# Scan by halves of the key channels, layer norms read from PSUM, out projection by channels

**Trace summary.** How to read it: one execution, slowest core, us unless ns; L and a number is a source line. 1 busy time by engine, 2 the same in 40 slices (tenths; PEclk the granted TensorE clock), 3 DMA queues, 4 the chain that set the end, 5 groups by cost and what they waited for, 6 DMA issues and landing times.

```text
span 152.2 us, 2777 instructions; the slowest of 8 cores (150.3 to 152.2 us)
## 1 busy us (share of the span) xinstructions
PE 144.5 (95%) x1055; PEld 118.7 (78%) x1055; DVE 100.9 (66%) x248; ACT 76.6 (50%) x194; POOL 31.6 (21%) x53
## 2 busy tenths in 40 slices
PE   7999999999989999999999799999899999999992
PEld 7589888687767788898977699999559356888881
DVE  4494963688695185966665664458999994347813
ACT  3142812785575478977765983171300942009510
POOL 1000000000640000000002004900998779000000
PEclk9999888899999999999999999999999999999999
DMA  5999999999996099999999500000000000000001
GB/s 161 239 296 306 334 326 377 329 336 249 334 336 263 15 269 299 308 323 329 323 349 351 196 2 0 4 2 0 0 4 0 0 0 0 4 0 0 0 0 54
DMA packets 4884, 25.57 MB, mean 168 GB/s; under 512 B 659, under 2 KB 987, under 8 KB 2440
## 3 DMA queue, kind: packets, MB, share of 16 engines
q1 hardware_dynamic: 4870, 25.40, 51.3%
q10 hardware_dynamic: 2, 0.00, 0.0%
HBM read 25.20 MB, written 0.20 MB: 167 GB/s over the span
## 4 chain that ended last, share of the span: by engine, by line
PE 77%; DVE 14%; ACT 5%; issue 2%; POOL 0%; DVEq 0%; ACTq 0%; POOLq 0%
PE PS L555 9%; PE PS L389 7%; PE PS L612 7%; PE PS L368 6%; PE PS L370 6%; PE PS L369 6%; DVE arena L1167 4%; PE PS L375 4%; PE PS L460 3%; PE PS L663 3%; DVE arena L1161 3%; PE PS L427 3%; PE PS L752 3%; PE PS L672 3%; PE PS L595 2%; PE PS L497 2%
## 5 line engine op out<-in xcount | busy, mean ns | idle before, releaser
L555 PEld LDWEIGHTS PS<-arena 128*128 128x128 f32 x128 | 16.3, 191 | 1.7 <-issue 0.4
L1286 POOL TENSOR_TENSOR arena<-arena 128x400 f32<-128x400 f32 x15 | 15.3, 1041 | 10.1 <-ACT arena L933 7.3
L555 PE MATMUL PS<-arena 128*128 128x100 f32 x128 | 16.2, 273 | 0.2 <-DVE arena L1072 0.2
L612 PE MATMUL PS<-arena 128*128 128x100 f32 x128 | 15.9, 275 | 0.3 <-POOL arena L1273 0.3
L612 PEld LDWEIGHTS PS<-arena 128*128 128x128 f32 x128 | 15.5, 192 | 0.7 <-issue 0.6
L1167 DVE TENSOR_TENSOR_SCAN arena<-PS,arena 128x400 f32<-128x400 f32 x16 | 15.5, 976 | 0.0
L375 PEld LDWEIGHTS PS<-arena 128*128 128x128 f32 x92 | 12.9, 211 | 2.7 <-issue 1.3
L375 PE MATMUL PS<-arena 128*128 128x128 f32 x92 | 13.7, 297 | 1.0 <-POOL arena L1238 1.0
L803 ACT ACTIVATE arena<-arena 100x461 f32<-100x461 f32 x16 | 10.7, 673 | 4.7 <-DVE arena L1017 4.7
L1085 DVE TENSOR_TENSOR down_w_lo<-arena,down_w_hi 128x512 fp32r<-128x512 f32 x16 | 11.0, 687 | 0.5 <-ACT down_w_hi L858 0.4
L1246 POOL TENSOR_TENSOR arena<-arena 100x512 f32<-100x512 f32 x2 | 2.5, 1280 | 38.1 <-DMA arena<-in_mlp_b 38.1
(11 more groups left out here) (192 smaller groups left out, 315.3 us busy)
## 6 DMA issues: line engine op xcount, KB each, us to landing
arena<-in_up_w SPq DMA_DIRECT2D x4, 1024.0 KB, 19.7
arena<-in_down_w SPq DMA_DIRECT2D x4, 1024.0 KB, 18.5
arena<-in_hk SPq DMA_DIRECT2D x4, 488.0 KB, 6.8
arena<-in_mix_w SPq DMA_DIRECT2D x1, 1280.0 KB, 7.7
arena<-in_v_w SPq DMA_DIRECT2D x1, 1024.0 KB, 10.8
arena<-in_q_w SPq DMA_DIRECT2D x2, 512.0 KB, 12.3
arena<-in_out_w SPq DMA_DIRECT2D x1, 1024.0 KB, 10.6
arena<-in_Wv SPq DMA_DIRECT2D x1, 1024.0 KB, 11.1
```

What stands on the lines that cost most here:

```text
L555: mm = pe.matmul(PS[:, UP_BANKS + j % 4, 0:T], up_w[:, j // UP_TILES, k, (j % UP_TILES) * P:(j % UP_TILES + 1) * P], normed[:, k, :], star ...
L612: mm = pe.matmul(PS[:, PROJ_BANK[f], m * T:(m + 1) * T], l1_w[name][:, k, m * P:(m + 1) * P], xf[f][:, k, :], start=(k == 0), stop=(k == K ...
L1286: pool.tensor_tensor(Z[:, t, :, :], Z[:, t, :, :], r32, ALU.mult).then_inc(p_pool, 1)
```

**Old kernel.**

| | before |
| --- | --- |
| median time of 2 runs | 153.86 us |
| the profiled execution's own time, and span of its slowest core | 154.45 us, 152.2 us |
| PE busy | 144.5 us (95%), 1055 instructions |
| DVE busy | 100.9 us (66%), 248 instructions |
| ACT busy | 76.6 us (50%), 194 instructions |
| POOL busy | 31.6 us (21%), 53 instructions |
| chain that ended last, by engine | PE 77%, DVE 14%, ACT 5% |
| mean granted clock, by core | 0.981 to 0.987 |

**Task.**

```python
# layer 0: attention, out projection, RMS norm, MLP
attn_out = attn_out @ out_w + out_b + residual
var = jnp.mean(jnp.square(attn_out), axis=-1, keepdims=True)
out = attn_out * jax.lax.rsqrt(var + EPS) * postnorm_w
x = jax.nn.gelu(out @ mlp_w1 + mlp_b1) @ mlp_w2 + mlp_b2 + residual
# layer 1: layer norm, token shift, five mixes, recurrence
xa = _ln(x, ln1_w, ln1_b)
sx = jnp.concatenate([state[:, i0 + 1][:, None], xa[:, :-1]], axis=1) - xa
t = jnp.tanh((xa + sx * maa_x) @ maa_w1).reshape(B, L, 5, -1)
m = jnp.einsum('blfd,fdc->blfc', t, maa_w2)      # mw, mk, mv, mr, mg
xw = xa + sx * (maa_w + mw)                      # xk, xv, xr, xg alike
w = jnp.exp(-jnp.exp(time_decay + jnp.tanh(xw @ decay_w1) @ decay_w2))
r, k, v, g = xr @ Wr.T, xk @ Wk.T, xv @ Wv.T, silu(xg @ Wg.T)
def step(s, inp):
    k_l, v_l, w_l, r_l = inp
    a = k_l[..., :, None] * v_l[..., None, :]
    out = jnp.einsum('bhs,bhst->bht', r_l, faaaa * a + s)
    return (a + w_l[..., None] * s, out)
_, outs = jax.lax.scan(step, s0, seq)
x = x + (group_norm(outs) * gn_w + gn_b) * g @ Wo.T
# then ln2, token shift, rr = sigmoid(xr2 @ fWr.T), kk = relu(xk2 @ fWk.T)^2
x = x + rr * (kk @ fWv.T)
```

**Modification.**

- The state is cut by half of the key tiles as well: 16 units, each of two value channels and two of the four key tiles. The first eight need only key, value and decay tiles 0 and 1; the other projections move between the spreads, and all collections behind the last spread. A spread is now four products of 200 columns.
- The out projection puts channels on partitions, so the transposes of the residual go; the mean square comes from a product with a matrix of ones.
- The residuals enter the banks of the MLP's and of the time-mixing's last product by a product with the identity. The layer norms read their statistics and values from these banks, and keep a copy afterwards. The MLP's last product is cut into two halves of 256 columns and runs four tiles behind.
- ScalarE's table loads behind the roots of the layer norms move behind the affine steps that follow them.
- Of the gate's bias, tiles 0 and 1 are still projected by themselves; tiles 2 and 3 are added to the gated value by VectorE.

```diff
-                for half in range(2):
-                    mm = pe.matmul(PS[0:T, OUT_BANKS + half, 0:HC], attn[:, k, :], out_w[:, k, half * HC:(half + 1) * HC],
+                for m in range(KT):
+                    mm = pe.matmul(PS[:, OUT_BANKS + m, 0:T], out_w[:, k, m * P:(m + 1) * P], attn[:, k, :],
                                    start=(k == 0), stop=(k == KT - 1))
...
+            def turn_normed(n):
                 for m in range(KT):
+                    if m % 2 == 0:
+                        pe.wait_ge(scaled, 2 * n + m // 2 + 1)
                     pe.transpose(PS[:, TURN_BANKS[m], 0:T], xn_ln[0:T, m * P:(m + 1) * P], ident[0:T, 0:T]).then_inc(ln_full, 1)
...
-            keep_warm(3, 7, ident)
-            for m in range(KT):
-                pe.wait_ge(res_done, m // 2 + 1)
-                pe.transpose(PS[:, RES_BANKS[m], 0:T], res1[0:T, m * P:(m + 1) * P], ident[0:T, 0:T]).then_inc(rn_full, 1)
+            def mlp_residual(half):
+                pe.matmul(PS[0:T, DOWN_BANKS[half], 0:HC], ident[0:T, 0:T], xb_mlp[0:T, half * HC:(half + 1) * HC],
+                          start=True, stop=False)
+            pe.wait_ge(xb_done, 1)
+            mlp_residual(0)
...
+                for half, b in enumerate(DOWN_BANKS):
+                    mm = split_product(PS[0:T, b, 0:HC], [x[:, k, :] for x in hid2],
+                                       [w[:, half * HC:(half + 1) * HC] for w in down2[k % RING]], False, k == MT - 1)
+                    if k == MT - 1:
+                        mm.then_inc(down_full, 1)
+                if k < MT - 1:
+                    mm.then_inc(down_step_done, 1)
...
-                    pe.wait_ge(rms_spread, 1)
-                    pe.transpose(PS[:, RES_BANKS[0], 0:T], rms_wide[0:T, :], ident[0:T, 0:T]).then_inc(rms_turned, 1)
-                if j >= 3:
-                    down_step(j - 3)
+                    pe.wait_ge(start_set, 6)
+                    for k in range(KT):
+                        pe.wait_ge(sq_done, k + 1)
+                        mm = pe.matmul(PS[:, RMS_BANK, 0:T], ones_sq, res_sq[:, k, :], start=(k == 0), stop=(k == KT - 1))
+                    mm.then_inc(rms_full, 1)
+                    mlp_residual(1)
+                if j >= 4:
+                    down_step(j - 4)
...
+            down_step(MT - 4)
             down_step(MT - 3)
...
+            def spread(n):
...
+                for i in range(2):
+                    for part in (1, 0):
+                        mm = pe.matmul(PS[:, VB_BANKS[n % len(VB_BANKS)], i * (N // 2):(i + 1) * (N // 2)], pick[:, t + i, :],
+                                       flat(v2[part][:, 2 * h:2 * h + 2, :]), start=(part == 1), stop=(part == 0))
+                mm.then_inc(vb_full, 1)
...
+            def collect(n):
...
+                for t in (2 * (n % UNITS), 2 * (n % UNITS) + 1):
+                    j, i = t % VQ, t // VQ
+                    pe.matmul(PS[j * DH:(j + 1) * DH, Y_BANK, h * (N // 2):(h + 1) * (N // 2)], gather[:, i, :],
+                              flat(Z[:, h * RS + t, :, :]), start=(i == 0), stop=(i == RS // VQ - 1)).then_inc(y_full, 1)
+            def project_residual():
+                pe.wait_ge(x1_done, 2)
+                pe.wait_ge(g_done, 1)
+                pe.wait_ge(bonus_done, 1)
+                for half, b in enumerate(WO_BANKS):
+                    pe.matmul(PS[0:T, b, 0:HC], ident[0:T, 0:T], x1[0:T, half * HC:(half + 1) * HC], start=True, stop=False)
...
-            pe.wait_ge(mix_tanh, 2)
-            project(VAL, "Wv")
...
             for k in range(KT):
                 mm = pe.matmul(PS[0:DEC, DEC1_BANK, 0:T], dec_w1[:, k, :], xf[W][:, k, :], start=(k == 0), stop=(k == KT - 1))
...
-            project(KEY, "Wk", (0, 1))
...
+            project(VAL, "Wv", (0, 1), v_tiles)
             pe.wait_ge(dec_tanh, 1)
             for m in range(KT):
                 mm = pe.matmul(PS[:, DEC2_BANK, m * T:(m + 1) * T], dec_w2[:, m * P:(m + 1) * P], dec_t, start=True, stop=True)
             mm.then_inc(dec2_full, 1)
-            project(KEY, "Wk", (2, 3))
...
+            project(KEY, "Wk", (0, 1), k_tiles)
             spread(0)
             spread(1)
-            project(REC, "Wr", (0, 1))
+            mix_first(1)
             spread(2)
-            project(REC, "Wr", (2,))
+            mix_product(REC)
             spread(3)
-            project(REC, "Wr", (3,))
+            project(VAL, "Wv", (2,), v_tiles)
             spread(4)
-            mix_product(GATE)
+            project(VAL, "Wv", (3,), v_tiles)
+            project(REC, "Wr", (0,), r_tiles)
             spread(5)
+            project(REC, "Wr", (1,), r_tiles)
             spread(6)
             spread(7)
+            pe.wait_ge(v_kept, 2)
+            project(KEY, "Wk", (2, 3), k_tiles)
             spread(8)
-            collect(0)
+            pe.wait_ge(lerp_done, LERP_ORDER.index(REC) + 1)
+            mix_product(GATE)
             spread(9)
-            collect(1)
+            pe.wait_ge(rk_done, 1)
+            project(REC, "Wr", (2,), r_tiles)
+            project(REC, "Wr", (3,), r_tiles)
             spread(10)
-            for m in range(KT):
-                project(GATE, "Wg", (m,))
-                spread(11 + m)
-            collect(2)
-            collect(3)
-            pe.wait_ge(rk_done, 1)
-            pe.wait_ge(lerp_done, GATE + 1)
+            project(GATE, "Wg", (0,), g_tiles)
+            spread(11)
+            project(GATE, "Wg", (1,), g_tiles)
+            spread(12)
+            project(GATE, "Wg", (2,), g_tiles)
+            spread(13)
+            project(GATE, "Wg", (3,), g_tiles)
+            spread(14)
+            pe.wait_ge(rk_done, 2)
             pe.matmul(PS[:, RK_BANK, 0:N], const("rk_sum"), flat(rk), start=True, stop=True).then_inc(rk_full, 1)
             spread(15)
-            collect(4)
-            for t in range(5, 9):
-                collect(t)
-            project_gate_bias(0)
-            project_gate_bias(1)
-            for t in range(9, RS):
-                collect(t)
-                if t == 10:
-                    project_gate_bias(2)
-            keep_warm(2, 7, ident)
+            for n in range(13):
+                collect(n)
+            project_residual()
+            collect(13)
+            project_gate_bias(0, 0)
+            collect(14)
+            collect(15)
+            project_gate_bias(0, 1)
             for half in range(2):
                 pe.wait_ge(y_done, half + 1)
                 pe.matmul(PS[:, CENTER_BANKS[half], 0:N // 2], const("gn_center"), flat(y[:, 2 * half:2 * half + 2, :]),
                           start=True, stop=True).then_inc(c_full, 1)
-            keep_warm(2, 3, ident)
+            project_gate_bias(1, 0)
             for m in range(KT):
...
-            pe.wait_ge(scaled, 2)
-            turn_normed()
-            keep_warm(3, 0, ident)
+            keep_warm(9, 7, ident)
+            turn_normed(1)
+            keep_warm(3, 3, ident)
...
+            for m in range(KT):
+                act.wait_ge(res_done, m + 1)
+                act.activation(res_sq[:, m, :], res[:, m, :], ACT.Square).then_inc(sq_done, 1)
+            act.wait_ge(rms_full, 1)
+            act.activation(rms_T, PS[:, RMS_BANK, 0:T], ACT.Sqrt, scale=1.0 / C, bias=eps[:, 0:1]).then_inc(rms_root, 1)
...
-            def layer_norm(n, b, following, mixes):
+            def layer_norm(n, b, mixes):
                 act.wait_ge(ln_var, n + 1)
                 act.activation(rstd[0:T, :], mean_var[0:T, 1:2], ACT.Sqrt, bias=eps[0:T, 1:2]).then_inc(ln_root, 1)
-                load_table(following)
...
+            def decays(h):
+                act.copy(bank(W_BANKS[h])[:, :, 0:1],
+                         act_spare[:, 0:1].rearrange("p (a b) -> p a b", b=1).to_broadcast([P, KT, 1])).then_inc(w_done, 1)
+                act.activation(bank(W_BANKS[h]).rearrange("p (i m) t -> p i m t", i=2)[:, :, :, 1:T],
+                               w_exp[:, 2 * h:2 * h + 2, 0:T - 1].rearrange("p (o m) t -> p o m t", o=1).to_broadcast(
+                                   [P, 2, KT // 2, T - 1]), ACT.Exp, scale=-1.0).then_inc(w_done, 1)
...
             act.wait_ge(dec_exp, KT)
-            act.activation(bank(W_BANK)[:, :, 1:T], w_exp[:, :, 0:T - 1], ACT.Exp, scale=-1.0).then_inc(w_done, 1)
-            act.wait_ge(proj_full, 2 * KT)
-            act.copy(k32, bank(PROJ_BANK[KEY])).then_inc(k_kept, 1)
...
-            act.wait_ge(proj_full, 3 * KT)
-            act.copy(r32, bank(PROJ_BANK[REC])).then_inc(r_kept, 1)
-            act.wait_ge(proj_full, 4 * KT)
-            act.activation(gate, bank(PROJ_BANK[GATE]), ACT.Silu).then_inc(g_done, 1)
+            decays(0)
+            keep(k_tiles, KEY, k32, 0, k_kept)
+            act.wait_ge(v_lo, 1)
+            keep(v_tiles, VAL, v32, 0, v_kept)
+            factors(1)
+            weigh_keys(0)
+            act.wait_ge(k_kept, 1)
+            act.wait_ge(ku_done, 2)
+            decays(1)
```

(120 more changed lines are left out.)

289 lines of the change are left out of this document (135 added, 154 removed).

**Estimate beforehand.** The prediction took TensorE to bound the stage where most of the change acts. 153.9 - 3 (scan) - 1.2 (second norm) - 0.3 (gate bias in the tail) gave near 149.4 us, range 145.5 to 155.0.

**Effect.** The edit saved 3.1% of the run time.

The change took the kernel from 153.95 us to 149.15 us (medians of 8 and 9 runs), a ratio of 0.9692 with a 95% interval of 0.9672 to 0.9713. In the profiled executions the slowest core's span fell from 152.2 to 147.0 us.

A forecast was written before the change was run, and what follows sets the result against it.

The forecast's parts named there:

- The rival cause, cheaper collections: Scan, follow-up runs' rival: collections in a run won its time; old kernel with all behind the spreads 1.5 to 2.5 us faster.
- The first outer product comes near 96 us: Start of the scan: TensorE puts off about 8 us of projections and mixing, so VectorE's first outer product comes near 96 us.
- About 3 us less at the last collection: End of the scan: TensorE's idle share between 103.9 and 116.4 us is recovered, about 3 us.
- The sum of TensorE's work hardly falls: TensorE's work: two gate-bias steps of about 1 us each go; a residual product and finer spreads come.
- Some of it lost where gate tiles wait for GpSimd: Scan: part of the 3 us gain is lost where gate tiles wait for GpSimd; no size given.
- Each layer norm loses the addition, half of the statistics and the table load; about 1.2 us on the second: Layer norms: addition 0.69, statistics 0.75 for two, load 1.28 us go, copies return some; second norm gains about 1.2 us.
- 0.3 us by the gate bias in the tail: Tail of the kernel: the gate-bias change saves 0.3 us.
- The MLP gains about 1 us at its start and returns it: MLP: about 1 us gained at its start, returned in the RMS and residual products.
- A rounded product of 200 columns may not keep the pace: Spreads: rounded 200-column products run at 353 ns, a spread of four takes over 1 us, kernel about 163 us; slower: chance 0.21.

**Why the prediction was right, and where it was not.**

The forecast was 149.4 us and the kernel took 149.15. That the number is so close is in part luck, as two of its terms were off in opposite directions: 3 us forecast up to the end of the scan where 4.7 were measured, and 1.5 us behind it where 0.4 were.

**Main cause.** The scan starts earlier, and it is VectorE's work from end to end: before the change VectorE was busy for 24.02 of the 24.80 us, after it for 24.95 of 26.00. With the state cut by halves of the key tiles, VectorE's first outer product starts at 95.33 us instead of 101.55. The stretch of projections ahead of it fell from 15.3 to 11.0 us; the other 1.7 of the 6.2 us were there when the stretch began, 0.5 from the MLP and 1.2 from the first layer norm. The scan itself grew from 24.8 to 26.0 us, so 4.8 us were left at VectorE's last product of the scan. The second layer norm added 0.4, which makes 5.2 at the end. With the first outer product moved back by 4.7 us in the changed kernel, and TensorE kept busy, 1.8 us were lost, at a granted clock of 0.825, where VectorE could win back 2.7 us because it waited less for spreads. Two cores that kept a clock of 0.99 in that run were about 3 us slower than the changed kernel's at full clock. The rival cause, cheaper collections, is smaller: with all collections moved behind the last spread in the kernel before, cores at full clock were 0.7 us faster, of 4.7 us for the whole change on such cores.

**"The first outer product comes near 96 us."** Right: 95.33. Deferring half of the value and key tiles is the mechanism that worked, though 1.7 of the 6.2 us came from the MLP and the first norm.

**"About 3 us less at the last collection."** Too small; it was 4.7 at the product behind it. The step that failed is the reading of the stage. The prediction took TensorE's sum of work as the limit of the scan and expected only its idle share back. It took 103.9 us for the start of the scan and gave the time from 116.4 us on to TensorE, because both engines were full there. VectorE had begun at 101.55, was busy for all but 0.8 us to its last product, and the sum over values started 1.05 us behind that product. So the scan hung on VectorE from end to end, and what TensorE had to do in it mattered only as far as it held up spreads. The work that the halves push into the scan held up few of them, since the collections left it. With six of them put back between the spreads VectorE waited 1.28 us more for spreads and the stage grew by 1.56 us (the kernel by 1.0%): a lone one costs 0.46 us and 0.17 in the next product, against 0.19 in a run. "The sum of TensorE's work hardly falls" left this out.

**"Some of it lost where gate tiles wait for GpSimd."** Right: TensorE waited 0.82 us there and VectorE 0.92 behind it. With the mix one unit earlier in GpSimd's queue the stage was 0.91 us shorter.

**"Each layer norm loses the addition, half of the statistics and the table load; about 1.2 us on the second."** The second norm gave 0.4 us and not 1.2, because the load was mis-sized: 1.28 us in the forecast, at most 0.2 in the run. From a norm's root to the next product it was 2.70 us before the change (83.26 to 85.96) and 2.70 after (81.62 to 84.32), since reciprocal, scaling and transposes ran beside the load. ScalarE's first affine step came 1.71 us behind the root before and 1.54 after, so the load held that step by 0.17 us. That the kept copies (0.75 us on VectorE for two) took these back by the next product is argued, not shown apart. With the loads put back right behind the roots the kernel was no slower; from the first norm's statistics to the first mix product it was even 0.26 us shorter, as the moved load delays the tanh. The Trainium skill, "ScalarE: Activation LUTs", What ACT_TABLE_LOAD costs, gives about 1283 ns for the load and about 1380 ns for a drain, 2.66 us for a switch. The trace has the 1.28 us, but the load starts 0.02 us behind the root's end (83.55 to 83.57) and the next instruction 0.01 us behind the load, so no such drain was paid here. The addition and the statistics did count: from the start of the last product to the root the first norm took 2.32 us before and 1.14 after. In the second norm, where the first half's addition had already overlapped the product, the whole way from the centering to the root fell by only 0.4 us (9.09 to 8.67).

**"0.3 us by the gate bias in the tail."** Nothing: from the first centering product to the output projection it took 4.19 us before and 4.22 after. VectorE's reciprocal of 0.78 us sets that stretch, and the added products and warm-up stood beside it.

**"The MLP gains about 1 us at its start and returns it."** It gained 1.79 us at its start and kept 0.46 at its last product.

**"A rounded product of 200 columns may not keep the pace."** This was the prediction's way to 163 us, and it did not come: 275 ns each, starts 0.11 us apart in a spread, against 344 ns and 0.18 for 400 columns.

**Open.** How much of the 3.1 us of the mixing and scan stage is lost at full clock when only the start moves back: it was measured at 0.825, and near full clock on two cores only. At 0.825 cheaper collections weigh more. There the kernel before, with all but its first two collections behind the last spread, was 1.3% faster (2.1 us), and with all sixteen there 2.6 us on the cores without a further fall of the clock. At full clock the gain of 0.7 us rests on six readings of single cores. The share of the out projection by channels and that of the norms' reading from PSUM were read from the timelines only.

**What to carry to other kernels.**

To find what bounds a stage with two full engines, cut it at the first and last instruction of the candidate, not at round slices, and ask which engine the next stage starts behind; here the answer was VectorE, and starting it earlier paid. An answer found at one clock need not hold at another, as a lower TensorE clock moves the balance between the engines. A slow step such as a table load only costs what stands directly behind it: compare the time between the fixed points on both sides of it before it is put into a sum. When work is moved between products of one kind, watch what it does to their company: small-tile products are cheap in a run and dear alone, and a gap left behind them can cost the clock.

**What the runs showed of the hardware.**

- A collection (two products with 32 weight columns and 200 moving ones) takes TensorE 0.46 us when it stands alone between full-width products, plus 0.17 us in the product behind it; in a run of thirteen, 0.19 us each.
- After 3.2 us in which TensorE was busy for 0.07 the granted clock was 0.50 for 6.1 us; after 3.9 us in which TensorE was busy for 1.92, it was 0.50 for 5.1 us. Eight passes of a projection tile then took 2.00 us instead of 1.11.
- On one chip cores ran the same kernel at a mean granted clock of 0.825 or of 1.00, in part side by side in one execution. The kernel before took 167.2 us at the one and 149.7 at the other, the changed kernel 162.9 and 145.0: the change gained 4.4 and 4.7 us.
- TensorE's products grew with that clock (275 to 308 ns for one of the projections), VectorE's scans did not (978 and 977 ns). So an edit that helps TensorE is worth more there: with all sixteen collections behind the last spread, instead of twelve, the kernel before gained 2.6 us at 0.825 and 0.7 at full clock.
